# h eight groups ahead, a ring of 7000 words, and a tail of 8 blocks that shares a lap

## The edit

Three things change together. `TAIL_GROUPS` goes from 4 to 2, and the tail's units follow the last seven of the body in the same lap of `raw`; that lap is loaded unit by unit, and the list of sizes for the lap before it goes. The rings of `adj_hi` and `adj_lo` shrink from 7500 to 7000 words. `h_hi` and `h_lo` get nine slots in place of five, and h runs up to eight groups ahead: stages 4 to 7 make two groups each, and the last six stages of the body make none. Within a stage the h products come after the second unit and no longer before the first; the bias is added at the stage's end, and the split into h_hi and h_lo is done in the next stage.

```diff
--- before.py
+++ after.py
@@ -44,7 +44,7 @@
 GROUPS = ([(FULL, 1, REST), (0, LEAD, P)]
           + [(k, GROUP_BLOCKS, P) for k in range(LEAD, FULL, GROUP_BLOCKS)])
 
-TAIL_GROUPS = 4
+TAIL_GROUPS = 2
 BODY = len(GROUPS) - TAIL_GROUPS
 
 
@@ -60,7 +60,6 @@
 TAIL_UNIT = 2
 
 
-LAST_BODY_LAP_CUTS = [1.8, 1.8, 1.8, 1.8, 1.8, 1, 1, 1, 1, 1, 1]
 
 
 
@@ -88,7 +87,6 @@
             if lap == 0 and at + ROWS > LAP - ROWS:
                 lap, at = 1, 0
             place(g, b, BODY_UNIT, 0, ROWS)
-    lap, at = lap + 1, 0
     for first, rows in RANGES:
         for g in range(BODY, len(GROUPS)):
             for b in range(0, GROUPS[g][1], TAIL_UNIT):
@@ -98,7 +96,6 @@
 
 UNITS = lay_out_units()
 LAPS = UNITS[-1].lap + 1
-TAIL_LAP = LAPS - 1
 
 
 def cut(at, end, sizes):
@@ -128,16 +125,10 @@
         end = max(u.at + u.words for u in UNITS[1:] if u.lap == lap)
         if lap == 0:
             cuts = cut(0, end, [1280, 1280, PIECE])
-        elif lap == TAIL_LAP - 1:
-            cuts = cut(0, end, [round(units * ROWS) for units in LAST_BODY_LAP_CUTS])
-        elif lap < TAIL_LAP:
+        elif lap < LAPS - 1:
             cuts = cut(0, end, [PIECE])
         else:
-            cuts, at = [], 0
-            for _, rows in RANGES:
-                n = rows * TAIL_GROUPS * GROUP_BLOCKS
-                cuts += cut(at, at + n, [TAIL_UNIT * rows])
-                at += n
+            cuts = [(u.at, u.words) for u in UNITS if u.lap == lap]
         for at, words in cuts:
             add(lap, at, words, P)
     return chunks, dram
@@ -178,7 +169,7 @@
 LAST_UNIT = [max(u for u in TAIL_UNITS if UNITS[u].first_row == first) for first, _ in RANGES]
 
 
-SPLIT_WORDS = 7500
+SPLIT_WORDS = 7000
 SPLIT_AT, SPLIT_BEFORE = ring([u.words for u in UNITS], SPLIT_WORDS)
 LOADS = 16
 
@@ -189,14 +180,17 @@
 
 
 ITEM_SLOTS = 3
-H_SLOTS = 5
+H_SLOTS = 9
 H_SUM_SLOTS = 2
 
 
 
 
 H_FIRST = 2
-H_IN = [[2], [3], [4, 5], [6, 7]] + [[c + TAIL_GROUPS] for c in range(4, BODY)]
+H_AHEAD = 8
+H_IN = ([[2], [3], [4, 5], [6, 7], [8, 9], [10, 11], [12, 13], [14, 15]]
+        + [[c + H_AHEAD] for c in range(8, len(GROUPS) - H_AHEAD)] + [[]] * (BODY - len(GROUPS) + H_AHEAD))
+H_UNIT = [min(1, GROUPS[c][1] - 1) for c in range(BODY)]
 assert [g for gs in H_IN for g in gs] == list(range(H_FIRST, len(GROUPS)))
 
 
@@ -484,10 +478,11 @@
             for g in range(H_FIRST):
                 h_of(g)
             for c in range(BODY):
-                for g in H_IN[c]:
-                    h_of(g)
-                for u in GROUP_UNITS[c]:
+                for n, u in enumerate(GROUP_UNITS[c]):
                     sum_unit(u)
+                    if n == H_UNIT[c]:
+                        for g in H_IN[c]:
+                            h_of(g)
                 if c == X_GROUP:
                     x_term()
             for u in TAIL_UNITS:
@@ -559,12 +554,14 @@
             for c in range(BODY):
                 for n, u in enumerate(GROUP_UNITS[c]):
                     split(u)
-                    if n == 0:
-                        for g in H_IN[c][:-1]:
+                    if n == H_UNIT[c] and c > 0:
+                        for g in H_IN[c - 1]:
                             h_split(g)
-                h_split(H_IN[c][-1])
             for u in TAIL_UNITS:
                 split(u)
+                if u == TAIL_UNITS[0]:
+                    for g in H_IN[BODY - 1]:
+                        h_split(g)
                 if u == LAST_UNIT[0] + NORM_END:
                     spread_first()
             deviation(1)
@@ -676,12 +673,11 @@
             for c in range(BODY):
                 for n, u in enumerate(GROUP_UNITS[c]):
                     rest(u)
-                    if n == 0:
-                        for g in H_IN[c][:-1]:
-                            h_add(g)
+                    if n == H_UNIT[c] and c > 0:
+                        for g in H_IN[c - 1]:
                             h_rest(g)
-                        h_add(H_IN[c][-1])
-                h_rest(H_IN[c][-1])
+                for g in H_IN[c]:
+                    h_add(g)
                 if c == X_GROUP:
 
                     dve.wait_ge(consts_ready, 1)
@@ -690,6 +686,9 @@
                                             ).then_inc(w_res_ready, 1)
             for u in TAIL_UNITS:
                 rest(u)
+                if u == TAIL_UNITS[0]:
+                    for g in H_IN[BODY - 1]:
+                        h_rest(g)
                 for s in range(len(RANGES) - 1):
                     if u == min(LAST_UNIT[s] + SUM_END[s], LAST_UNIT[s + 1]):
                         residual(s)
```

## What the kernel has to compute

```python
h = item_feat @ W_item.T + b_item      # 10000 x 128
b = user_feat @ W_user.T + b_user      # user_feat is x, 10000 x 128
x = layernorm(x + relu(adj @ h + b))   # adj is 10000 x 10000, f32
```

## Baseline

| | |
|---|---|
| time, median of three runs | 185.3 us (184.93 to 185.36) |
| the profiled execution | 184.45 us, span 182.4 us |
| spans of the 8 cores | 181.6 to 182.4 us |
| granted TensorE clock, mean by core | 0.973 to 0.995 |
| TensorE busy | 167.7 us (92%) |
| VectorE busy | 142.8 us (78%) |
| ScalarE busy | 111.6 us (61%) |
| DMA | 56.75 MB, mean 311 GB/s |
| chain that ended last | DMA 47%, TensorE 43% of the span |

### One profiled run, no edit

One profiled execution on the slowest core, in us unless ns is written; L12 is line 12 of the kernel. 1 busy time (PEld: TensorE's weight loads), 2 busy tenths in 40 slices (PEclk: granted clock), 3 DMA queues, 4 the chain that ended last, 5 costly groups with the idle time before them and its releaser, 6 DMA issues.

```text
span 182.4 us, 2401 instructions; the slowest of 8 cores (181.6 to 182.4 us)
## 1 busy us (share of the span) xinstructions
PE 167.7 (92%) x894; PEld 141.1 (77%) x894; DVE 142.8 (78%) x158; ACT 111.6 (61%) x126; POOL 1.1 (1%) x8
## 2 busy tenths in 40 slices
PE   5388999999999999999989999979999999999980
PEld 1277979797788888898868886868788888887970
DVE  0168697978597989788779886786997997789983
ACT  3047392838484767477375936392986766779813
POOL 2000000000000000000000000000000000000000
PEclk9996999999999999999999999999999999999996
DMA  5999999999999999999999999999999999999503
GB/s 180 285 297 346 325 349 331 345 340 341 341 345 340 340 367 328 320 314 323 355 349 335 346 345 317 342 341 328 321 341 343 336 299 330 318 361 341 157 0 84
DMA packets 12739, 56.75 MB, mean 311 GB/s; under 512 B 1350, under 2 KB 2856, under 8 KB 8888
## 3 DMA queue, kind: packets, MB, share of 16 engines
q1 hardware_dynamic: 12312, 56.27, 92.6%
q10 hardware_dynamic: 416, 0.33, 0.7%
HBM read 55.96 MB, written 0.64 MB: 310 GB/s over the span
## 4 chain that ended last, share of the span: by engine, by line
DMA 47%; PE 43%; DVE 4%; ACT 3%; issue 1%; ACTq 0%; SPq 0%; DVEq 0%
DMA raw<-adj_t 43%; PE acc L444 37%; PE ps_h L423 4%; DMA items<-item_t 3%; ACT adj_hi L521 3%; DVE adj_lo L606 2%; PE acc L456 1%; DVE h_sum L590 1%; PE ps_y L465 0%; ACT o L548 0%; DVE y L615 0%; PE ps_y L476 0%; DVE o L663 0%; ACTq L551 0%; ACT h_hi L510 0%
## 5 line engine op out<-in xcount | busy, mean ns | idle before, releaser
L521 ACT CAST adj_hi<-raw 128x1250 fp32r<-128x1250 f32 (+4 forms) x87 | 97.1, 1141 | 46.1 <-DMA raw<-adj_t 45.9
L606 DVE TENSOR_TENSOR adj_lo<-raw,adj_hi 128x1250 fp32r<-128x1250 f32 (+4 forms) x87 | 113.4, 1336 | 15.2 <-ACT adj_hi L521 15.1
L444 PE MATMUL acc<-adj_hi,h_lo 128*128 128x496 f32 (+3 forms) x237 | 62.0, 365 | 4.1 <-ACT adj_hi L521 4.0
L444 PE MATMUL acc<-adj_lo,h_hi 128*128 128x496 f32 (+3 forms) x237 | 60.9, 360 | 0.3
L444 PE MATMUL acc<-adj_hi,h_hi 128*128 128x496 f32 (+3 forms) x237 | 59.8, 355 | 0.0
L444 PEld LDWEIGHTS acc<-adj_hi,h_lo 128*128 128x128 f32 (+1 forms) x237 | 40.0, 192 | 11.6 <-issue 5.1
L444 PEld LDWEIGHTS acc<-adj_lo,h_hi 128*128 128x128 f32 (+1 forms) x237 | 40.0, 191 | 8.9 <-DVE adj_lo L606 3.4
L444 PEld LDWEIGHTS acc<-adj_hi,h_hi 128*128 128x128 f32 (+1 forms) x237 | 40.2, 191 | 6.0
L590 DVE TENSOR_TENSOR h_sum<-ps_h,item_side 128x512 f32<-128x512 f32 (+2 forms) x21 | 13.8, 657 | 16.0 <-PE ps_h L423 15.9
L423 PE MATMUL ps_h<-item_side,items 128*128 128x128 f32 (+1 forms) x158 | 22.2, 289 | 4.0 <-DMA items<-item_t 4.0
L423 PEld LDWEIGHTS ps_h<-item_side,items 128*128 128x128 f32 (+1 forms) x158 | 20.3, 201 | 6.1 <-issue 5.5
(11 more groups left out here) (30 smaller groups left out, 12.2 us busy)
## 6 DMA issues: line engine op xcount, KB each, us to landing
raw<-adj_t SPq DMA_DIRECT2D x25, 1024.0 KB, 25.7
raw<-adj_t SPq DMA_DIRECT2D x5, 1125.0 KB, 28.6
items<-item_t SPq DMA_DIRECT2D x8, 512.0 KB, 25.5
raw<-adj_t SPq DMA_DIRECT2D x8, 498.0 KB, 19.3
raw<-adj_t SPq DMA_DIRECT2D x8, 496.0 KB, 18.6
raw<-adj_t SPq DMA_DIRECT2D x6, 625.0 KB, 27.6
raw<-adj_t SPq DMA_DIRECT2D x8, 256.0 KB, 14.1
raw<-adj_t SPq DMA_DIRECT2D x2, 784.0 KB, 28.5
```

What stands on the lines that cost most here:

```text
L444: last = nc.tensor.matmul(acc[s][:, 0:rows], weights[0:unit.parts, h_slot, unit.b0 + b, :], moving[0:unit.parts, at:at + rows], start=not ...
L521: nc.scalar.copy(split_of(adj_hi, u), raw_of(UNITS[u])).then_inc(hi_ready, 1)
L606: nc.vector.tensor_tensor(split_of(adj_lo, u), raw_of(UNITS[u]), split_of(adj_hi, u).bitcast(FP32), ALU.subtract).then_inc(lo_ready, 1)
```

## On the chip

Slower: a run takes 0.7% more time than it did.

The changed kernel takes 186.55 us (median of 7 runs, 186.08 to 187.68) against 185.14 us before (7 runs): a ratio of 1.007, 95% interval 1.0045 to 1.0094, so 0.83 to 1.74 us slower. Some executions fell in a slower state; the ratios and mean spans in this document leave them out, the medians of the times do not.

What follows compares the result with a forecast made beforehand. The prediction took transfers to bound the kernel from 20 to about 170 us, then work behind the last byte, with VectorE nearly the limit. Plus 0.8, minus 0.3 gave plus 0.5 us: 185.8 us, range 184.0 to 187.2.

Steps and rivals of the forecast that it cites:

- the side: Whole kernel: slower, plus 0.5 us; chances slower 0.40, within 0.3% 0.33, faster 0.27.
- The transfers bind up to 170 us, the change leaves them alone, and the work behind the last byte decides: From 20 to about 170 us: DMA engines full at 324 GB/s, same bytes loaded, last part of adj^T at about 172 us.
- The squares come just ahead of the last four casts, and VectorE with its statistics sets the end: Short tail: 1.56 us of squares ahead of 2.56 us of casts; VectorE's statistics end near 177.6 us.
- VectorE's wait of 0.75 us for TensorE: Before the last residual in the kernel before: 0.75 us is all that a lighter TensorE can return.
- In the long tail the squares came early enough for the casts behind them to catch up: Kernel before, ScalarE: squares from 161.96 to 163.52 us, with five long and eight short casts behind to catch up.
- Plus 0.8 us behind the last byte: End of the tail: statistics end near 177.6 us, 0.8 us past the 176.80 at which the last residual began.
- Minus 0.3 us, as the last byte lands earlier: Tail loads: eight blocks fewer in small pieces may bring the last byte 0.3 to 0.4 us earlier.

## Review

### Why the prediction was right about the side and short on the size

**The forecast.** It said 0.5 us slower (185.8 us); measured were 1.41 us (186.55 against 185.14, ratio 1.007, interval 1.0045 to 1.0094). The time lies in the range that was given, 184.0 to 187.2.

**The main cause.** The loss comes from the shorter tail. The squares (ScalarE) and the scaling (VectorE) of the first range of rows start four units after that range's last one, and in either tail the sums behind them wait for them. With a tail of 8 blocks those four units are the whole second range, and only four short units are left behind in which to win the time back, where the tail of 16 has four long and eight short ones. From the cast ahead of the squares to the last residual, where VectorE takes the last range's sums out of the accumulator, the changed kernel takes a fixed 7.7 us on all eight cores, while the bytes behind that cast take 3.1 us to load at 335 GB/s; in the tail of 16 blocks it was 15.8 us against 12.3. The overhang, the chain less the loading behind its start, grows from 3.5 to 4.6 us, 1.1 us; taken from the landings in the traces it grows from 3.4 to 4.7, 1.4 us.

An estimate gives the size too. In the kernel before TensorE takes 1.35 us for a long unit (three pairs of sums, 0.45 us each) and 0.72 us for a short one (0.24 us a pair), while at 335 GB/s they load in 1.52 and 0.78 us. Four long and four short units fewer behind the squares are then about 0.9 us less won back.

Runs bear it out: the tail of 8 blocks alone, with h and the rings as before, had the whole loss (ratio 1.0084); the rest of the change alone had none (0.9973); a tail of 12 blocks had an overhang of 3.8 us, a ratio of 0.9994 and a mean span of the cores 0.49 us longer; and without squares and scaling the changed kernel came to 1.0011.

**"The transfers bind up to 170 us, the change leaves them alone, and the work behind the last byte decides": right only in that the change leaves them alone.** The rate was 326 GB/s at 150 to 160 us against 324. That SyncE's loads wait 45.5 us for h products, and not 6.3, costs nothing that shows: with the earlier h products and the shorter rings alone the kernel did not become slower. But the transfers bind only up to the part ahead of the squares. In the kernel before that part lands at 160.0 to 161.0 us, and 15.8 us later, on every core, comes the last residual; the last byte lands anywhere from 172.2 to 173.6 us in between.

**"The squares come just ahead of the last four casts, and VectorE with its statistics sets the end": right on seven of the eight cores.** On core 4 the chain that ended last goes from the cast through squares, scaling, four adj_lo, the second residual and the statistics to the last residual, without a stop, and on six other cores it ends the same way. VectorE's wait of 0.75 us for TensorE was gone. But TensorE is level with it: on core 5, the slowest, TensorE's last sum ends at 179.99 us and the statistics at 179.98, and the chain runs through TensorE past the squares. By this trace, less work on VectorE and ScalarE alone would have won nothing there.

**"In the long tail the squares came early enough for the casts behind them to catch up": wrong.** The forecast counted five long casts and eight short ones behind the squares; there are four long and eight short, as the timeline's row of five takes in one short cast. The kernel before with its squares computed twice had a chain longer by 1.0 us and took 0.65% more: there was nothing left to absorb them. TensorE's record looked unbroken from 128 us on, and I read that as an engine with a backlog. The backlog ended at 165.81 us, where it took up the first adj_lo behind the scaling 0.04 us after VectorE had made it. The squares lay on the path in both kernels. The side of the forecast rested on this step, so that it came out right is in part luck.

**"Plus 0.8 us behind the last byte": mis-sized.** I put the stretch behind the squares together from the ends of VectorE's work and let it use up the 0.75 us of waiting. Counted as a chain against the bytes behind it, the term is 1.1 us, or 1.4 by the landings.

**"Minus 0.3 us, as the last byte lands earlier": did not come.** In the changed kernel the last byte sets nothing: the last four casts run back to back 2.5 us after the start of the long cast ahead of the squares. What acts on the end is when that long part lands; on core 5 the chain through TensorE starts even earlier, at the first long part of the second range.

**Open.** The tail alone lengthened the mean span of the cores by 1.48 us. The overhang accounts for 1.1 us of it by a rate of 335 GB/s and for 1.4 by the landings of one execution of each kernel; no run tells which is nearer. Nor is it shown how much a short tail loses without the squares and the scaling: taking them out of the changed kernel left its mean span 0.40 us above that of the kernel before, which still had them, and they were not taken out of the kernel before.

### What to carry to other kernels

Where side work stands in the queue of an engine that also feeds the stream, take the last part that lands ahead of it: the chain from that landing to the end, less the transfer time of the bytes behind it, is what the kernel pays. Here each unit behind the side work was, by the estimate above, a little quicker to sum than to load (1.35 us against 1.52 for a long one), so a longer stretch behind it won time back, and a tail cut in half lost it. A distance that is equal on all cores while its start moves by microseconds points to such a chain; an engine that looks busy without a gap may still have no backlog left.

### What was not expected of the hardware

The last parts land after the transfers have thinned out: on core 5 of the changed kernel the DMA engines are busy 16% of 170 to 175 us, while ScalarE still waited 0.22 us for the part that it took up at 172.22. The Trainium skill, "DMA: Bandwidth & Descriptors", section "Why a DMA increments its semaphore by 16 and not by 1", says that a transfer runs on up to 16 engines that finish independently, and that it is complete only when all have. That agrees with a low mean share beside a late landing; no run here shows the sixteen engines one by one.

The same kernel before took 185.14 us on one chip and 187.87 and 187.89 us on two others, a difference twice as large as the effect studied; only ratios from one chip could tell the variants apart.
